# Key tails and new keys landed contiguously, context rows landed in pairs

### Which function is being tuned?

```python
def xattn(x, k_cache, v_cache, wq, wk, wv, wo):        # k_cache = v_cache = ctx_2048
    q = jnp.einsum('bsd,ed->bse', x, wq)                # x: (8, 64, 1024), layer-normed
    k_new = jnp.einsum('bsd,ed->bse', x, wk)
    v_new = jnp.einsum('bsd,ed->bse', x, wv)
    k = jnp.concatenate([k_cache, k_new], axis=1)       # (8, 1601 + 64, 1024)
    v = jnp.concatenate([v_cache, v_new], axis=1)
    scores = jnp.einsum('bqd,bkd->bqk', q, k) / math.sqrt(1024)
    attn = jax.nn.softmax(scores, axis=-1)
    return jnp.einsum('bqd,ed->bqe', jnp.einsum('bqk,bkd->bqd', attn, v), wo)

x = x + xattn(layernorm(x), ctx_2048, ctx_2048, wq, wk, wv, wo)
x = x + self_attention(layernorm(x), w_qkv, w_out)      # 16 heads, rope, causal
x = x + experts(layernorm(x), Wg, Wu, Wd, Wr)           # 8 experts, silu(gate) * up, then down
```

### What was edited?

The key tail of a batch lands as one run of 528 floats per partition, and the new keys behind it as one run of 512. The split into `hi` and `lo` reads the two runs apart and writes them interleaved, so it is two instructions for that unit on ScalarE and two on VectorE. New keys are stored by batch, which cuts each store into runs of 64 floats. A unit of context holds two neighbouring rows in each partition, and the transposes of the softmax take every second column to match.

```diff
@@ -163,7 +163,7 @@
         def sem(name):
             return ctx.enter_context(nc.semaphore(name))
 
-        new_k_d = nc.dram_tensor("new_keys_t", (P, C, TOK), F32).ap()
+        new_k_d = nc.dram_tensor("new_keys_t", (B, P, C * QL), F32).ap()
         x_mid_d = nc.dram_tensor("x_mid", (P, TT * D), F32).ap()
         new_v_d = nc.dram_tensor("new_values", (TOK, D), F32).ap()
         x_norm_d = nc.dram_tensor("x_norm", (TOK, D), F32).ap()
@@ -389,17 +389,17 @@
             def load_keys(k, b, per=0, i=0, first=False):
                 for u in range(6):
                     load(k + u, keys_d[b, u], per, i)
-                view = raw_of(k + 6)[:, 0:C * (KTAIL + QL)].rearrange("p (c n) -> p c n", c=C)
-                load(k + 6, tail_d[b], per, i, view[:, :, 0:KTAIL])
+                whole = raw_of(k + 6)[:, 0:C * (KTAIL + QL)]
+                load(k + 6, tail_d[b].rearrange("p c n -> p (c n)"), per, i, whole[:, 0:C * KTAIL])
                 if first:
 
                     for s in range(2):
                         sp.wait_ge(kv_stored[s], 16 * 8)
-                sp.dma_start(view[:, :, KTAIL:], new_k_d[:, :, bass.ds(b * QL, QL)]).then_inc(new_landed, 16)
+                sp.dma_start(whole[:, C * KTAIL:], new_k_d[b]).then_inc(new_landed, 16)
 
             def load_values(k, b, per=0, i=0):
                 for u in range(6):
-                    load(k + u, ctx_d[b, 2 * P * u:2 * P * (u + 1), :].rearrange("(j p) d -> p j d", p=P), per, i,
+                    load(k + u, ctx_d[b, 2 * P * u:2 * P * (u + 1), :].rearrange("(p j) d -> p j d", j=2), per, i,
                          raw_of(k + u).rearrange("p (j d) -> p j d", j=2))
                 load(k + 6, ctx_d[b, KFULL:KV, :], per, i, raw_of(k + 6)[0:KREM, 0:D])
                 sp.dma_start(raw_of(k + 6)[QL:P, D:2 * D],
@@ -442,7 +442,8 @@
         def _(pool):
             for f in range(C):
                 pool.wait_ge(evacuated, O_QK + C + f + 1)
-                pool.dma_start(new_k_d[:, f, :], kvs[:, f % 2, :]).then_inc(kv_stored[f % 2], 16)
+                pool.dma_start(new_k_d[:, :, f * QL:(f + 1) * QL].rearrange("b p n -> p b n"),
+                               kvs[:, f % 2, :].rearrange("p (b n) -> p b n", b=B)).then_inc(kv_stored[f % 2], 16)
             for n in range(8):
                 g, t = n // TT, n % TT
                 pool.wait_ge(evacuated, O_V + n + 1)
@@ -531,6 +532,15 @@
                 return whole[:, 0:C * (KTAIL + QL)]
             return whole
 
+        def tail_parts(buf, k):
+
+            whole = part(buf, k, KEY_LAST)
+            if buf is raw:
+                return (whole[:, 0:C * KTAIL].rearrange("p (c n) -> p c n", c=C),
+                        whole[:, C * KTAIL:].rearrange("p (c n) -> p c n", c=C))
+            by_chunk = whole.rearrange("p (c n) -> p c n", c=C)
+            return by_chunk[:, :, 0:KTAIL], by_chunk[:, :, KTAIL:]
+
         def kind_of(pos):
             return {6: KEY_LAST, 13: VALUE_LAST}.get(pos % PER_BATCH)
 
@@ -551,6 +561,11 @@
                     name, value = free[k - RING + per]
                     grows = free[k - RING + 2 * per][1] - value
                     act.wait_ge(release[name], grows * i + (value - grows) if per else value)
+                if kind == KEY_LAST:
+                    (hi_a, hi_b), (raw_a, raw_b) = tail_parts(hi, k), tail_parts(raw, k)
+                    act.activation(hi_a, raw_a, ACT.Copy)
+                    act.activation(hi_b, raw_b, ACT.Copy).then_inc(hi_done, 1)
+                    return
                 act.activation(part(hi, k, kind), part(raw, k, kind), ACT.Copy).then_inc(hi_done, 1)
 
             def deviation(n, t):
@@ -807,6 +822,11 @@
             def split(k, per=0, i=0, kind=None):
 
                 dve.wait_ge(hi_done, k + 1 + per * i)
+                if kind == KEY_LAST:
+                    (lo_a, lo_b), (raw_a, raw_b), (hi_a, hi_b) = (tail_parts(a, k) for a in (lo, raw, hi))
+                    dve.tensor_tensor(lo_a, raw_a, hi_a, ALU.subtract)
+                    dve.tensor_tensor(lo_b, raw_b, hi_b, ALU.subtract).then_inc(lo_done, 1)
+                    return
                 dve.tensor_tensor(part(lo, k, kind), part(raw, k, kind), part(hi, k, kind),
                                   ALU.subtract).then_inc(lo_done, 1)
 
@@ -1421,11 +1441,14 @@
 
                 pe.wait_ge(p_ready, s + 1 + 2 * i)
                 for kc in range(NCH):
-                    a = kc * P if kc < 13 else KV
                     n = P if kc < 12 else (KREM if kc == 12 else QL)
+                    if kc < 12:
+                        columns = bass.ds(2 * P * (kc // 2) + kc % 2, P, step=2)
+                    else:
+                        columns = slice(KFULL, KV) if kc == 12 else slice(KV, KEYS)
                     rows = slice(QL, P) if kc == NCH - 1 else slice(0, n)
                     ins = turned(ps[rows, 4 + kc // 8, (kc % 8) * QL:(kc % 8 + 1) * QL],
-                                 s, slice(a, a + n), kc in (0, NCH - 1))
+                                 s, columns, kc in (0, NCH - 1))
                     if kc == 7:
                         ins.then_inc(pt_ready, 1)
                 if s == 0:
```

### Where does the old version spend its time?

How to read it: one execution, slowest core, us unless ns; L and a number is a source line. 1 busy time by engine, 2 the same in 40 slices (tenths; PEclk the granted TensorE clock), 3 DMA queues, 4 the chain that set the end, 5 groups by cost and what they waited for, 6 DMA issues and landing times.

```text
span 1308.3 us, 18916 instructions
## 1 busy us (share of the span) xinstructions
PE 1214.6 (93%) x7634; PEld 1046.4 (80%) x7634; DVE 829.7 (63%) x1013; ACT 628.3 (48%) x562; POOL 97.2 (7%) x82
## 2 busy tenths in 40 slices
PE   4999989888998899999999399999999999999995
PEld 3888766666766688888888398989999999999894
DVE  7332479999999746645546465656556565656464
ACT  4111279888888733113543244444454445454430
POOL 0000100000000000000000011212111111111101
PEclk9999989999998799999999599999999999999998
DMA  7235299999999763421233356676766766676632
GB/s 297 92 129 193 73 360 359 347 388 368 366 356 380 278 267 131 159 97 65 81 123 129 127 184 213 213 213 202 228 212 203 214 218 207 219 209 222 192 128 32
DMA packets 68053, 277.14 MB, mean 212 GB/s; under 512 B 22456, under 2 KB 22600, under 8 KB 45344
## 3 DMA queue, kind: packets, MB, share of 16 engines
q1 hardware_dynamic: 57312, 245.58, 52.3%
q0 software_dynamic: 10688, 30.81, 9.2%
HBM read 258.02 MB, written 18.35 MB: 211 GB/s over the span
## 4 chain that ended last, share of the span: by engine, by line
PE 72%; DVE 13%; DMA 8%; issue 3%; ACT 2%; POOL 0%; SPq 0%; ACTq 0%; DVEq 0%; POOLq 0%
PE ps L1291 22%; PE ps L1292 21%; PE ps L1293 21%; DVE lo L810 10%; DMA out<-y,target 2%; PE ps L1455 2%; DMA raw_more<-new_values 2%; ACT hi L554 1%; PE ps L1387 1%; PE ps L1677 1%; DMA raw<-context 1%; DMA raw<-new_values 1%; DVE scores L888 1%; DMA raw<-keys 1%; PE ps L1406 1%
## 5 line engine op out<-in xcount | busy, mean ns | idle before, releaser
L810 DVE TENSOR_TENSOR lo<-raw,hi 128x2048 fp32r<-128x2048 f32 (+1 forms) x204 | 458.0, 2258 | 173.7 <-ACT hi L554 171.4
L554 ACT ACTIVATE hi<-raw 128x2048 fp32r<-128x2048 f32 (+1 forms) x204 | 383.3, 1888 | 292.8 <-PE ps L1293 270.7
L1291 PE MATMUL ps<-act_hi,hi 128*128 128x240 f32 (+1 forms) x1152 | 333.3, 289 | 9.9 <-DVE act_lo L833 4.8
L1293 PE MATMUL ps<-act_hi,lo 128*128 128x240 f32 (+1 forms) x1152 | 334.2, 290 | 0.0
L1292 PE MATMUL ps<-act_hi,hi 128*128 128x240 f32 x1024 | 283.1, 276 | 0.0
L1291 PEld LDWEIGHTS ps<-act_hi,hi 128*128 128x128 f32 x1152 | 219.0, 190 | 17.7 <-DVE act_lo L833 5.2
L1293 PEld LDWEIGHTS ps<-act_hi,lo 128*128 128x128 f32 x1152 | 219.6, 191 | 5.2
L1292 PEld LDWEIGHTS ps<-act_hi,hi 128*128 128x128 f32 x1024 | 193.8, 189 | 0.3
L1291 PE MATMUL ps<-hi,act_hi 128*128 128x512 f32 x384 | 151.2, 394 | 0.0
L1293 PE MATMUL ps<-hi,act_lo 128*128 128x512 f32 x384 | 149.7, 390 | 0.0
L1292 PE MATMUL ps<-lo,act_hi 128*128 128x512 f32 x384 | 149.5, 389 | 0.0
(11 more groups left out here) (204 smaller groups left out, 1348.0 us busy)
## 6 DMA issues: line engine op xcount, KB each, us to landing
raw<-weights SPq DMA_DIRECT2D x128, 1024.0 KB, 4.9
raw<-keys SPq DMA_DIRECT2D x32, 1024.0 KB, 10.1
raw<-context SPq DMA_DIRECT2D x32, 1024.0 KB, 9.4
raw_more<-keys SPq DMA_DIRECT2D x16, 1024.0 KB, 10.3
raw_more<-context SPq DMA_DIRECT2D x16, 1024.0 KB, 9.7
xq<-x_in SPq DMA_DIRECT2D x4, 512.0 KB, 6.5
new_keys_t<-kvs POOLq DMA_DIRECT2D x8, 256.0 KB, 3.1
new_values<-kvs POOLq DMA_DIRECT2D x8, 256.0 KB, 2.3
```

The source lines that it names most:

```text
L554: act.activation(part(hi, k, kind), part(raw, k, kind), ACT.Copy).then_inc(hi_done, 1)
L810: dve.tensor_tensor(part(lo, k, kind), part(raw, k, kind), part(hi, k, kind), ALU.subtract).then_inc(lo_done, 1)
L1291: pe.matmul(out, a_hi, b_hi, start=first, stop=False)
L1293: return pe.matmul(out, a_lo, b_hi, start=False, stop=last)
```

### How fast was the old version?

| | |
|---|---|
| median of 3 runs (lowest, highest) | 1305.7 us (1304.93, 1308.2) |
| profiled execution, and its span | 1310.41 us, 1308.3 us |
| busy share of the span: TensorE, VectorE, ScalarE | 93%, 63%, 48% |
| VectorE busy from 215 to 437 us, six stretches of 37 us | 211.4 of 222 us |
| split of one unit, 215 to 455 us: VectorE, ScalarE | 2.28 us, 1.91 us |
| 1 MB from issue to landing, 215 to 455 us: keys, context (into `raw`) | 10.4 us, 9.8 us |
| 264 KB of `key_tail`, 256 KB of new keys: issue to landing | 8.1 us, 8.1 us |
| stores of new keys: 8, first and last issue | 79.1 us, 117.2 us |
| one store of new keys (256 KB), issue to landing | 3.1 us |

### What was expected?

The prediction took the cross attention's DMA queues as full, with VectorE next: of some 35 us DMA time freed, 10 us come back, less 1.5 us for extra splits, about 8.5 us, giving 1297 us, 8 in 10 between 1288 and 1305.

### Did it help?

The kernel needs nearly the same time, 0.47% less.

The kernel with the change takes 1300.22 us in the median of 20 runs (1294.37 to 1308.98), the kernel before 1305.37 us beside it (1301.7 to 1311.98). The ratio is 0.9953 with a 95% interval of 0.9936 to 0.9971, by which the change is worth 6.1 us, between 3.8 and 8.4; the two medians differ by 5.15 us.

The account below looks back on a forecast made before the run.

Parts of the forecast that it names:

- the 8.5 us forecast: Whole kernel: about 8.5 us less, from 10 us of landing waits saved less 1.5 us for two splits.
- DMA time freed: Cross attention: at 415 GB/s the 85.2 MB would take 205 us instead of 240, freeing some 35 us.
- the 13,883 small packets: Cross attention: packets under 512 B among 29,715, described as 264 B and 256 B runs of key tails and new keys.
- the dips that it counted: Cross attention: the rate falls from about 415 GB/s to 270 or 290 where the small packets pass.
- "VectorE comes next": Cross attention: most freed DMA time can't be cashed, as VectorE is busy 34.1 to 35.6 of 37 us.
- The cap: Cross attention: 1.2 to 1.4 us a batch back, over seven to eight batches 10 us, of 35 us freed.
- Rows of 8 KB add little: Context loads: halving their packets adds little, since keys already land in 8 KB rows and context takes no longer.
- The added costs: Two splits for one cost 1.5 us in all; every-second-column transposes are on TensorE, with a few us to spare a batch.
- The stores of new keys, feared at 10 us each: Projection: strongest way to slower; at 10 us each, eight stores make it 36 us late, some 16 hidden, for 1317 us.

Follow-up runs that it names:

- the shortened kernel with the change: The kernel with the change, VectorE splitting only the first 1,024 of 2,048 columns of each full unit of values: 1299.19 us, ratio 0.9937 to the kernel before.

### Why was the prediction right, and where it wasn't?

The forecast was 1297 us, between 1288 and 1305; measured were 1300.22 us, 6.1 us below the kernel before by the ratio (3.8 to 8.4). Direction and range hold, and the 8.5 us forecast lie just above the upper end of that. Two steps on the way were wrong, and they offset each other: that the number came out near is in good part luck.

**The main cause.** The cross attention runs at the pace of the DMA queues, before the change and after it, and the change takes work off them: the packets of a batch add up to 37.47 us on 16 engines before and 35.68 us after, while the loads of a batch come every 37.4 and 36.3 us. Of those 1.8 us, 1.4 come from the key tails and new keys (2,048 packets of 256 and 264 B, which take 2.76 us, become 256 packets that take 1.38 us) and 0.4 from context in 8 KB rows. Contiguous tails and new keys alone brought a ratio of 0.9965 (0.9948 to 0.9982), the context pairs alone 0.9986 (0.9968 to 1.0005). That a full queue's packet time equals the time of a batch would prove nothing by itself; that it is the limit rests on both sides of a test: with fewer and larger packets a batch got shorter, and with less work on VectorE it did not (below). TensorE (33.7 to 35.9 us of 37 after the change) and ScalarE (32.8 to 33.8) were relieved in no run; that neither sets the pace is argued from the full queues, not tested.

The stage from the first exponentials to the last output became 7.7 us shorter in the two profiled executions. From the second batch's exponentials to the last batch's, six steps, 9.0 us went (36.93 to 35.43 us a step), and 1.4 us behind them, while the step from the first batch's to the second's grew by 2.8 us. In that first step TensorE's granted clock was 0.65 in the mean from 178.5 to 198 us, where it was 0.82 before. In the kernel with the change in which VectorE splits only half of each full unit of values it was 0.82 again and the step 27.1 us, so the loss isn't shown to come from the change. A part of the queue time freed was lost there in this execution: from the second key tail to the third the queues had 36.0 us of packets in 39.4 us (38.5 in 38.4 before the change), and in the five batches behind that they were full (35.6 us of packets in 35.7).

**DMA time freed: mis-sized.** The prediction took the rate at which the quiet slices run, 415 GB/s, for the rate that the whole stage would reach, and got 35 us, over 5 us a batch. It is 1.8 us a batch, some 12 us. Among the 13,883 small packets it also counted 1,595 of 4 B, which the change doesn't take away. Half of the dips that it counted belong to the last unit of values, 129 rows of 4 KB, which the change doesn't touch; they are still there after it, and loading 64 of its 65 context rows doesn't remove them. The other half shrinks, but 256 packets of 2 KB still cost 1.38 us.

**"VectorE comes next": fell.** The forecast capped the 35 us of freed DMA time at 10, because VectorE was idle only 1.8 us a batch. After the change VectorE does fill its time, 36.6 to 36.9 us of 37 in the best stretches. But with 1,024 columns in place of 2,048 in the split of value units, which brings it to 30.3 to 31.1 us, the kernel with the change took 1299.19 us (0.9937, 0.9914 to 0.9961), the same as without the cut within the intervals, and the step between the exponentials of two later batches went from 35.43 to 35.35 us; the kernel before took 0.9995 of its time with the same cut. VectorE is nearly full because its work per batch happens to be close to the time of the queues. The cap came out near the true gain since the queues gave back about as much as VectorE had to spare, which is luck and not the mechanism.

**Rows of 8 KB add little: not refuted, not settled.** The prediction put the halved number of context packets at next to nothing. With them alone the gain in time, some 1.8 us, is not clear of zero, but they take 0.4 to 0.8 us of queue time off a batch, beside 1.3 to 1.4 for the key tails and new keys.

**The added costs: held.** The prediction put the two splits in place of one at 1.5 us in all, without a working. They take 1.38 us on VectorE where one took 1.23, eight times, or 1.2 us; on ScalarE 1.26 us where one took 1.06. Since VectorE isn't the limit, I take it that not even that is paid in full; no run tests it. Weight loads of the transposes grew from 157 to 219 ns in the mean on TensorE, which the prediction took to have room; no run tests them apart from the 8 KB rows. The stores of new keys, feared at 10 us each, land in 3.4 us in place of 3.1.

On small packets the Trainium skill ("DMA: Bandwidth & Descriptors", section "Why small descriptors are slow (HBM only)") states, as one of two causes, a fixed overhead per packet, 27% for 256 B. The trace of this case shows more in all: the 256 B loads take a median of 22 ns each in the kernel before, 11.6 bytes a ns, and the 8 KB rows a median of 313 ns, 26 bytes a ns, so that a byte costs 2.2 times as much. At 2,112 B, with a median of 86 ns in the kernel with the change, it is 25 bytes a ns.

The Trainium skill ("Perfetto Trace Analysis", "Identifying the Most-Contended Engine") advises to judge DMA by its throughput and not by its occupancy. Here occupancy, 0.99 to 1.02 in every stretch of 37 us from 215 to 400 us before and after, told the limit, and the rate told in which slices it was wasted; both were needed, and the trace agrees only in part.

### What carries over to other kernels?

Size the relief of a full queue by the durations of the packets that go away, less those that come, and not by the best rate of the stage: 2,048 packets of about 260 B cost 2.8 us of sixteen engines, and their replacement still 1.4. An engine that is 98% busy beside a queue with a share of 1.0 is not thereby the limit; cut its work and see whether the time follows. Time the steps of a pipeline one by one before taking their mean: one first step that varied by 2.8 us hid what the others agreed on. Ask of every dip which transfer it belongs to before counting it as gain.

### What did the runs show of the hardware that was not expected?

The 4 KB rows of the last unit of values (65 of context on partitions 0 to 64, 64 new ones on partitions 64 to 127) take 258 to 283 ns in the mean (medians 267 to 289) in the kernel with the change, in that with VectorE's shortened split and in that with 64 context rows besides, where the 4 KB rows in the kernel before, nearly all of them of full units, take a median of 159. Rows of 8 KB beside them are slowed as well: from 338 to 344 us, in the kernel with the change and the shortened split, the median of those that start in each microsecond lies between 480 and 645 ns, and before 337 and after 344 us at 309 to 315 ns. It is the same with 64 context rows as with 65. The cause wasn't found.

While TensorE waited 4.3 us for `lo`, to 188.1 us in the kernel before and to 185.2 us in the kernel with the change, its granted clock fell to 1.2 GHz. It stayed there from 185.7 to 192.5 us in the one and from 184.0 to 197.6 us in the other. Over the eight traces the longer stretch went with a step 2 to 3 us longer (29.7 to 30.0 us, where it was 27.1 to 28.0). What decides between the two wasn't found.

A store of 1,024 pieces of 256 B from GpSimd's queue costs 0.35 us more to issue than one of 128 pieces of 2 KB (0.89 against 0.54 us), and 0.3 us more to land.

The part behind the cross attention, which no kernel here changes, took 841.8 us in the profile after (from the last `attended` at 451.8 us to the end at 1293.6) and 846.0 us before (462.3 to 1308.3), and 852.5 us in the shortened kernel with the change (448.3 to 1300.8). Single executions can't be compared closer than that; what makes it differ is open.
